# Attention on turned raw inputs with centred weights, and a shorter setup, in a four-layer kernel

### What is the reference?

```python
x = x + gat(layernorm(x), adj)        # attention over the graph: what the change touches
x = x + mamba(layernorm(x))           # the scan
x = x + ode(layernorm(x), adj)        # eight Euler steps, as powers of one matrix L
x = x + experts(layernorm(x))

def gat(h, adj, W, a):                # h: 16 x 512 x 128
    Wh = h @ W
    s1, s2 = Wh @ a1, Wh @ a2
    e = leaky_relu(s1[:, :, None] + s2[:, None, :])
    e = where(adj == 0, -inf, e)
    return softmax(e) @ Wh
```

### What does the change do?

x comes from the host in two layouts, by rows and turned. TensorE multiplies the raw turned x by weights from which the mean over the inputs is taken off, so that no normalised h is made; the factor 1/sqrt(variance) is applied when Wh is copied from PSUM. The column s2 of Wh is spread over all partitions by four matmuls with the unit matrix. GpSimd makes h2 (it was VectorE), in its order after the power for batch b+5. The projection runs four batches ahead and stands before the step products. L, the mask and the statistics of the first batches move from the setup into VectorE's start of the attention, and the first product with own rows into rounds 1 and 2. The core of the diff:

```diff
-                pe.wait_ge(S("L_known"), T)
-                pe.wait_ge(S("own_loaded"), 16)
-                own_power(1)
...
+                pe.wait_ge(S("w_raw"), 2)
+                pe.matmul(b_small[:, 256:386], m.ONES[:, :], WRAW[:, :], start=True, stop=True).then_inc(S("w_sums"), 1)
...
+                dve.wait_ge(S("w_sums"), 1)
+                dve.scalar_tensor_tensor(out=m.WEXT[:, :], in0=b_small[:, 256:386], scalar=-1.0 / P, in1=WRAW[:, :],
+                                         op0=ALU.mult, op1=ALU.add)
...
-        RING = 4
-        H = [mem.sb(f"gat_h{u}", P, T, P) for u in range(2)]
-        HTS = [mem.sb(f"gat_ht{u}", P, N) for u in range(2)]
-        WH = [mem.sb(f"gat_wh{k}", P, T, 129) for k in range(RING)]
...
+                    pool.wait_ge(S("x_stats_kept"), b + 1)
                     pool.tensor_tensor(m.RSTD[:, at], m.RSTD[:, at], m.MHALF[:, 0:T], ALU.pow).then_inc(S("x_rstd"), 1)
-                    pool.tensor_scalar(m.NMEAN[:, at], m.MV[:, at, 0], -1.0, None, ALU.mult).then_inc(S("x_rstd"), 1)
...
-                def norm(b):
-                    wait(pool, S("h_turned"), b - 1)
-                    wait(pool, S("x_rstd"), 2 * (b - m.FIRST + 1))
+
...
+                def norm2(b):
+                    pool.wait_ge(S("rstd1"), b + 1)
+                    if b < B - 1:
...
                     for t in range(T):
                         q = b * T + t
-                        pool.tensor_scalar(H[b % 2][:, t, :], m.X[:, q * P:(q + 1) * P], m.NMEAN[:, q:q + 1],
-                                           m.RSTD[:, q:q + 1], ALU.add, ALU.mult).then_inc(S("h_ready"), 1)
-
...
+                        pool.tensor_scalar(h2(b)[:, t, :], m.X[:, q * P:(q + 1) * P], m.MV[:, q:q + 1, 0],
+                                           m.RSTD[:, q:q + 1], ALU.subtract, ALU.mult).then_inc(S("h2_ready"), 1)
...
                 for b in range(5):
-                    norm(b)
+                    x_rstd(b)
...
-                        norm(b + 4)
-                    if m.FIRST <= b + 5 < B:
+                    if b + 5 < B:
                         x_rstd(b + 5)
+                    if 2 <= b:
+                        norm2(b - 2)
                     if 2 <= b:
                         add_bias(b - 2)
...
                 def keep_wh(b):
                     dve.wait_ge(S("wh_product"), b + 1)
+                    dve.wait_ge(S("x_rstd"), b + 1)
                     wait(dve, S("mixed"), (b - RING + 1) * T)
-                    dve.tensor_copy(WH[b % RING][:, 0:2, :], b_wh[0][:, 0:260].rearrange("p (t n) -> p t n", t=2)[:, :, 0:129])\
+                    dve.tensor_tensor(WH[b % RING][:, 0:2, :], b_wh[0][:, 0:260].rearrange("p (t n) -> p t n", t=2),
+                                      m.RSTD[:, b * T:b * T + 2].unsqueeze(2).broadcast_to([P, 2, 130]), ALU.mult)\
                        .then_inc(S("wh_ready0"), 1)
...
-                def norm2(b):
-                    dve.wait_ge(S("rstd1"), b + 1)
-                    if b < B - 1:
...
-                    for t in range(T):
-                        q = b * T + t
-                        dve.tensor_scalar(h2(b)[:, t, :], m.X[:, q * P:(q + 1) * P], m.MV[:, q:q + 1, 0],
-                                          m.RSTD[:, q:q + 1], ALU.subtract, ALU.mult).then_inc(S("h2_ready"), 1)
...
+                def laplacian(t):
+                    dve.wait_ge(m.adj_loaded, 16 * T)
+                    dve.tensor_scalar(m.L[:, t, :], m.NEGM[:, t, :], m.SG[:, 1, t:t + 1], None, ALU.mult).then_inc(S("L_adj"), 1)
...
+                x_stats(0)
+                x_stats(1)
+                keep_wh(0)
+                for t in range(T):
+                    laplacian(t)
+                keep_wh(1)
+                x_stats(2)
+                keep_wh(2)
+                no_edges()
+                for t in range(T):
+                    diagonal(t)
+                dve.wait_ge(S("mask_known"), 1)
+                x_stats(3)
+                keep_wh(3)
+                mask(0, range(T))
+                tops(0)
+                out_weights()
+                mask(1, range(T))
+                tops(1)
+                x_stats(4)
+                dve.wait_ge(S("soon_loaded"), 16 * 4)
...
                 for b in range(B + 3):
                     if b < B:
                         evacuate(b, 1)
...
+                    if b + 4 < B:
+                        keep_wh(b + 4)
                     if b + 2 < B:
-                        keep_wh(b + 2)
                         mask(b + 2, range(T))
...
-                    if m.FIRST <= b + 5 < B:
+                    if b + 5 < B:
                         x_stats(b + 5)
-                    if 2 <= b <= B + 1:
-                        norm2(b - 2)
...
-                def transposes(b):
-                    wait(pe, S("ht_ready"), b)
-                    wait(pe, S("dt_raw"), b - 5)
-                    wait(pe, S("own_copied"), sum(k <= b - 3 for k in OWN_HALVES))
-                    for t in range(T):
-                        pe.wait_ge(S("h_ready"), b * T + t + 1)
-                        mm = pe.transpose(b_turn[:, t * P:(t + 1) * P], H[b % 2][:, t, :], m.IDENT[:, :])
-                    mm.then_inc(S("h_turned"), 1)
-
                 def project(b):
-                    u = b % 2
-                    pe.wait_ge(S("ht_ready"), b + 1)
-                    wait(pe, S("masked"), b * T)
-                    pe.matmul(b_s2[:, :], m.WA2B[:, :], HTS[u][:, :], start=True, stop=True).then_inc(S("s2_ready"), 1)
+                    pe.wait_ge(m.xt_loaded[b % 4], 16 * (b // 4 + 1))
                     wait(pe, S("wh_ready0"), b)
                     wait(pe, S("wh_ready1"), b)
                     for t in range(T):
                         at = 130 * (t % 2)
-                        mm = pe.matmul(b_wh[t // 2][:, at:at + 129], HTS[u][:, t * P:(t + 1) * P], m.WEXT[:, :],
+                        mm = pe.matmul(b_wh[t // 2][:, at:at + 130], m.XT[b % 4][:, t * P:(t + 1) * P], m.WEXT[:, :],
                                        start=True, stop=True)
                     mm.then_inc(S("wh_product"), 1)
...
+                def spread_s2(b):
+                    wait(pe, S("masked"), b * T)
+                    pe.wait_ge(S("wh_ready0"), b + 1)
+                    pe.wait_ge(S("wh_ready1"), b + 1)
+                    for t in range(T):
+                        mm = pe.matmul(b_s2[:, t * P:(t + 1) * P], WH[b % RING][:, t, 129:130].broadcast_to([P, P]), m.IDENT[:, :],
+                                       start=True, stop=True)
+                    mm.then_inc(S("s2_ready"), 1)
...
+                project(0)
+                spread_s2(0)
+                project(1)
+                pe.wait_ge(m.out_w_loaded, 16 * 3)
+                for g in range(2):
+                    mm = pe.transpose(b_o[1][:, 128 * g:128 * g + 128], m.WO[:, g, :], m.IDENT[:, :])
+                mm.then_inc(S("wo_turned"), 1)
+                project(2)
+                pe.wait_ge(S("wo_copied"), 1)
+                for g in range(2):
+                    mm = pe.matmul(b_o[1][:, 256 + 128 * g:384 + 128 * g], WOT[:, 128 * g:128 * g + 128], m.WL[:, :],
+                                   start=True, stop=True)
+                mm.then_inc(S("wf_product"), 1)
+                project(3)
+                spread_s2(1)
+                spread_s2(2)
                 for b in range(B + 3):
                     if b < B:
                         turn(b, 0)
                         turn(b, 1)
+                    if b + 4 < B:
+                        project(b + 4)
                     if 3 <= b:
                         step_products(b - 3)
                     if b in OWN_HALVES:
-                        pe.wait_ge(S("dt_raw"), b - 2)
+                        wait(pe, S("dt_raw"), b - 2)
                         own_rows(OWN_HALVES[b])
                     if b < B:
                         mix(b, 0)
                         turn(b, 2)
                         mix(b, 1)
-                    if b + 3 < B:
-                        transposes(b + 3)
-                    if b < B:
                         turn(b, 3)
                         mix(b, 2)
                     if b + 3 < B:
-                        project(b + 3)
+                        spread_s2(b + 3)
                     if 2 <= b <= B + 1:
                         transposes2(b - 2)
...
                     if b < B:
                         evacuate(b, 0)
-                    if b + 2 < B:
-                        keep_wh(b + 2)
                     if b + 1 < B:
                         exp(b + 1, 0)
+                    if b + 4 < B:
+                        keep_wh(b + 4)
+                    if b + 1 < B:
                         exp(b + 1, 1)
```

More of the change, by code:

```diff
@@ L153, in load_later, with load_x, load_xt @@
             later.append((rows[32 * c + 2:32 * c + 2 + 2 * HEADS, T * P:], IN["seg_right"]))
-    for dst, src in later:
-        sp.dma_start(dst, src).then_inc(m.later_loaded, 16)
```

(187 more changed lines are left out.)

62 lines of the change are left out of this document (28 added, 34 removed).

### What does the profiler show before the change?

How to read it: one execution, slowest core, us unless ns; L and a number is a source line. 1 busy time by engine, 2 the same in 40 slices (tenths; PEclk the granted TensorE clock), 3 DMA queues, 4 the chain that set the end, 5 groups by cost and what they waited for, 6 DMA issues and landing times. The chain is left out here.

```text
span 677.9 us, 15536 instructions; the slowest of 8 cores (668.8 to 677.9 us)
## 1 busy us (share of the span) xinstructions
PE 603.0 (89%) x4823; PEld 482.3 (71%) x4823; DVE 525.8 (78%) x1534; ACT 459.3 (68%) x944; POOL 415.4 (61%) x585
## 2 busy tenths in 40 slices
PE   1769999999875889999999999999997989977984
PEld 1558898888874667777777777778763667876662
DVE  4446988897877678999999999999977658534896
ACT  0179888888837888888888898988853223305572
POOL 2623545543241478999999999999995723212453
PEclk9989999999987899999999999999997979998799
DMA  7830000000000000000000000000000000000001
GB/s 183 204 84 1 1 2 2 2 2 1 1 1 18 13 11 12 11 11 12 12 12 12 12 11 12 12 11 13 9 1 2 0 1 1 1 0 1 0 1 31
DMA packets 21297, 12.35 MB, mean 18 GB/s; under 512 B 5048, under 2 KB 19360, under 8 KB 21216
## 3 DMA queue, kind: packets, MB, share of 16 engines
q1 hardware_dynamic: 19584, 11.10, 6.6%
q10 hardware_dynamic: 1632, 0.27, 0.2%
HBM read 8.47 MB, written 0.79 MB: 14 GB/s over the span
## 5 line engine op out<-in xcount | busy, mean ns | idle before, releaser
L1264 DVE SCALAR_TENSOR_TENSOR mb_conv<-mb_b_proj,conv_w,mb_conv 128x511 f32<-128x511 f32 (+1 forms) x141 | 104.3, 744 | 6.5 <-ACT mb_conv L1045 3.9
L583 PE MATMUL gat_b_o<-gat_wh,gat_probs_t 128*128 128x128 f32 x512 | 71.1, 283 | 6.5 <-ACT gat_probs_t L675 6.5
L583 PEld LDWEIGHTS gat_b_o<-gat_wh,gat_probs_t 128*128 128x128 f32 x512 | 64.1, 196 | 8.3 <-ACT gat_probs_t L675 7.8
L1214 POOL TENSOR_TENSOR mb_y_gated<-mb_y,mb_z 128x256 f32<-128x256 f32 x64 | 47.8, 746 | 16.0 <-DVE mb_y L1311 16.0
L1276 DVE TENSOR_TENSOR mb_seg_exp<-mb_seg_exp,mb_xh 128x512 f32<-128x512 f32 x64 | 52.5, 821 | 4.2 <-ACT mb_seg_exp L1078 4.2
L1185 POOL TENSOR_TENSOR mb_xdt<-mb_xh,dt 128x256 f32<-128x256 f32 x64 | 45.8, 716 | 16.1 <-ACT mb_xh L1090 16.1
L1189 POOL TENSOR_TENSOR mb_xd<-mb_xh,d_wide 128x256 f32<-128x256 f32 x64 | 53.3, 833 | 0.0
L933 PEld LDWEIGHTS mb_b_y<-mb_xdt,mb_seg_exp 128*64 128x64 f32 x1024 | 40.4, 137 | 17.2 <-issue 15.6
L1078 ACT ACTIVATE mb_seg_exp<-mb_b_seg 128x512 f32<-128x512 f32 x64 | 38.5, 602 | 18.8 <-PE mb_b_seg L897 18.6
L933 PE MATMUL mb_b_y<-mb_xdt,mb_seg_exp 128*64 128x64 f32 x1024 | 50.1, 228 | 0.0
L1861 POOL TENSOR_TENSOR ex_hw<-ex_r,router_wide 128x512 f32<-128x512 f32 x16 | 26.3, 1643 | 35.5 <-ACT ex_r L1973 21.5
(11 more groups left out here) (340 smaller groups left out, 1955.9 us busy)
## 6 DMA issues: line engine op xcount, KB each, us to landing
X<-in_x SPq DMA_DIRECT2D x16, 256.0 KB, 5.9
mb_ct<-mb_xbc SPq DMA_DIRECT2D x16, 128.0 KB, 2.2
seg_rows_in<-cum_rows SPq DMA_DIRECT2D x128, 2.0 KB
adj<-in_adj SPq DMA_DIRECT2D x4, 256.0 KB, 6.3
w<-in_L_ffn_W SPq DMA_DIRECT2D x2, 512.0 KB
seg_rows_in<-cum_rows SPq DMA_DIRECT2D x64, 4.0 KB
w<-in_L_ffn_Wo SPq DMA_DIRECT2D x1, 512.0 KB
out<-ex_out SPq DMA_DIRECT2D x2, 256.0 KB, 2.3
```

The lines of the kernel that those rows point to most:

```text
L583: mm = pe.matmul(b_o[u][:, t * P:(t + 1) * P], PT[t % 2][:, s, :], WH[b % RING][:, s, 0:128], start=(s == 0), stop=(s == T - 1))
L1214: pool.tensor_tensor(YG[q % 2][:, 0:INNER], Y[q % 2][:, :], ZS[b % 2][:, c, :], ALU.mult).then_inc(S("y_ready"), 1)
L1264: op = dve.scalar_tensor_tensor(out=dst, in0=bank_of(b, k)[:, 0:N - back], scalar=m.CW[:, g, 3 - back:4 - back], in1=dst, op0=ALU.mult, op ...
```

### How fast was the old version?

| what | before |
| --- | --- |
| time, median of 3 | 679.69 us (678.85 to 681.36) |
| profiled execution, its time and its span | 679.65 us, 677.9 us |
| TensorE busy | 603.0 us, 89% of the span |
| VectorE busy | 525.8 us, 78% |
| ScalarE busy | 459.3 us, 68% |
| GpSimd busy | 415.4 us, 61% |

### Faster or slower?

Change in run time: +6.2%.

The changed kernel takes 721.21 us (median of four; 721.07 to 721.88) against 679.83 us before: a ratio of 1.0616, with a 95% interval of 1.0595 to 1.0637. It is 41.4 us slower.

The account below looks back on a forecast made before the run. The prediction took attention rounds to be bound by a cross-engine chain in which GpSimd's normalisation waits behind the power for late statistics. Its sum was 679.7 + 20 - 9 + 1 + 3, about 694 us, range 682 to 706.

Parts of the forecast that it names:

- The closed chain of a round: Attention rounds: late statistics delay GpSimd's power, then normalisation; last h2 tile 2.6 us later, TensorE waits before last mix and next turns.
- The displaced projection: Attention rounds: the projection, about 0.9 us, moves ahead of the step products for which VectorE's dt addition waits.
- The normalisation on GpSimd at 1.73 us: Attention rounds: GpSimd normalises batch b-2 in 1.73 us, after the 1.04 us power for batch b+5.
- The clock, +3 us: Attention rounds: waits like the earlier 3.75 us one, after which a mix took 2.07 us, may slow TensorE again: +3 us.
- Rounds 2 to 10, +20 us in all: Middle attention rounds: the later last h2 tile costs 2.2 us a round on average, +20 us.
- The start, -9 us with 1 us given back: Start: smaller setup brings the first mix about 9 us earlier; two more own halves give back 1 us.
- The last rounds, -2 us, and the tail, +2 us: End of attention: the last rounds save 2 us and the tail costs 2 us.
- The forecast of the other side: Attention: the wait hides behind other slack, rounds stay near 10 us, the start's gain stands: 669 us; faster 0.13.

### Why was the prediction right in its mechanism and wrong in its size?

The forecast was 694 us (682 to 706; its terms add up to 694.7), slower with a chance of 0.80; the kernel took 721.2 us.

The main cause is the order of two steps on GpSimd: the power of the variance of batch b+5, which needs statistics that VectorE reaches late in a round, stands ahead of the normalisation of batch b-2, for which TensorE's transposes and next round wait. With the power put behind the normalisation and the bias that follows it, and nothing else changed, the kernel took 670.7 us, 50.5 us less than as changed and 1.6% below the kernel before. The two sizes below that the forecast missed, the slower normalisation and the clock, cost rounds 2 to 10 time only in this order: with it exchanged TensorE did not wait for the normalisation there, and its clock was 1.00.

Step by step:

- **The closed chain of a round.** The forecast named it: statistics on VectorE, power and normalisation on GpSimd, transposes and last mix on TensorE, then the next round. This was right. The trace shows 8.3 us to the end of the statistics, and 28.6 us of TensorE's waits in nine rounds; with the order exchanged these waits are gone. That the transposes of h2 "already wait" in the kernel before was overstated: the waits came to 0.4 us in the nine rounds.
- **The displaced projection**, 0.9 us later for VectorE's dt addition, which waits for the step products behind it. This was right: the addition starts 2.54 us into the round in place of 1.68 us.
- **The normalisation on GpSimd at 1.73 us.** This step failed in its size. The forecast took the time of the earlier normalisation on the same engine, which adds minus the mean; the new one subtracts the mean and took 3.12 us. That is 1.39 us a round, 12.5 us in nine. By the forecast's sum the last h2 tile would come 11.1 us into the round; in a traced round it came after 12.5 us, later by just this. With the adding form put in alone, the four tiles took 1.73 us and the kernel 703.4 us, 17.9 us less.
- **The clock, +3 us.** This step failed in its size too. In six of the nine rounds TensorE ran the last mix at half speed, 1.91 us for a mix that takes 1.06 us, and in six the first turns, wholly or in part. With the order exchanged the same mixes, turns and projections took 12.4 us less, which is what this term measured. The granted clock over the nine rounds was 0.88, against 1.00 both before and with the order exchanged, the two levels behind such a mean being 1.2 and 2.4 GHz. TensorE had waited 1.4 to 3.3 us ahead of the first transpose of h2 and 0.3 to 0.5 us ahead of each of the other three. Such waits did not always cost the clock: behind a first wait of about 1.4 us the last mix took 1.06 us in two rounds and 1.9 us in three. The Trainium skill, "TensorE: Matmul & The Clock Gate", section "What's actually happening", says that "the default state is throttled, and activity releases the throttle"; this trace agrees, with 0.82 in a round that opened after such waits and 0.97 in one that opened without them.
- **Rounds 2 to 10, +20 us in all.** They cost +44.0 us: 15.0 us each, where the forecast came to 12.3 us and 3 us of clock in all. Of the 21.0 us that the forecast lacked, the normalisation accounts for 12.5 us and the clock, beyond its 3 us, for 9.4 us; together that is 0.9 us more than is missing.
- **The start, -9 us with 1 us given back.** The first mix came 7.5 us earlier and not 9 us, but rounds 0 and 1 then ran faster than before, and round 2 started 10.7 us earlier: right in kind, and nearly 3 us better.
- **The last rounds, -2 us, and the tail, +2 us.** They gave -2.6 and +4.0 us; in the tail, two normalisations of 3.12 us and a bias between them stand one behind the other on GpSimd.
- **Nothing after attention.** The scan and what follows took 6.7 us more. This is no part of the chain above, and the forecast had no term for it. The traces place it: about 3 us in the first 41 us of the scan and about 3 us just ahead of the last layer, in both at a granted clock of 0.73 in place of 0.84. In the kernel with the order exchanged, one core ran these two stretches at 0.73 and took 477.0 us for the whole part, and another core of the same execution ran them at 0.85 to 0.87 and took 468.9 us. So the program alone does not set it; why the clock differed there stays open.

The forecast of the other side, rounds that stay near 10 us for a time of 669 us, is what the kernel does once the order is exchanged: rounds of 9.4 us and 670.7 us. The rest of the change is a gain, 1.6% in that kernel.

### What carries over to other kernels?

When work moves to an engine with time to spare, look at what stands ahead of it in that engine's program and when that is released: an instruction that waits for something late holds back everything behind it. Take the time of a moved instruction from a row with the same operation on the same engine; here another arithmetic form differed by 1.8 times. Price a new wait on TensorE together with the half speed of the matmuls that may follow it: here that cost 12.4 us, and the slower form 12.5 us.

### What did the runs show of the hardware?

On GpSimd, a `tensor_scalar` over 128 x 128 elements of f32 that subtracts a per-partition value and multiplies by another took 0.79 to 0.81 us, and one that adds and multiplies took 0.45 us, wherever the value stood. On VectorE the subtracting form took 0.34 us. Four tiles in a row took 3.12 us (subtract) and 1.73 us (add) on GpSimd and 1.12 us (subtract) on VectorE. The Trainium skill, "GPSIMD Engine Reference", section "Elementwise — side-by-side cycle accounting", puts GpSimd at about half of VectorE's speed for an addition of two tensors. No run here shows that addition on both engines; for the subtracting form the ratio measured here is 2.8.
